# Loads by tile and half, second operands in PSUM, and a split exponential made by ScalarE in a cross-attention and FFN block

## The chip, the cores and the metric

The kernel runs on 8 cores of one Trainium2 chip. Each core computes 512 of the 4096 tokens and holds a copy of all weights; no core talks to another. The metric is the device time of the slowest core in microseconds (us), the median of several runs. PE is TensorE, DVE is VectorE, ACT is ScalarE, POOL is GpSimd and SP is SyncE, which issues DMAs and waits.

## The reference

For x of 4 x 1024 x 256 and a context of 4 x 77 x 256, all float32:

```
h   = layernorm(x)                                     # over 256, eps 1e-5
Q,K,V = h@Wq.T+bq, ctx@Wk.T+bk, ctx@Wv.T+bv            # 16 heads of 16
x   = x + (softmax(Q K^T / 4) V) @ Wo.T + bo
u   = layernorm(x)
f   = gelu(bq3(u) @ bq3(w_fc).T + b_fc)                # 256 -> 1024
out = x + bq3(f) @ bq3(w_proj).T + b_proj              # 1024 -> 256
```

`bq3` is a block quantisation: each block of 32 neighbours of the contraction axis shares the exponent of its largest magnitude, and mantissas are rounded to 3 bits. It is applied to the weights, to the second LayerNorm's output and to the GELU's output. The scores must be good to nearly float32, since a rounding that falls the other way moves a whole quantisation step.

## The kernel before, in words

A core has 4 token tiles of 128 rows (`NT`), two halves of 256 tokens (`u`), and 77 keys per head. Everything is written out by hand: each engine has one list of calls (the blocks `sync`, `gpsimd`, `tensor`, `scalar`, `vector`), executed in order, and semaphores join the lists. An instruction that waits therefore holds back all that stands behind it on its engine. There is no planner.

**Loads.** SP issues x for tiles 0 and 1 (`x0`), Wk, x for tiles 2 and 3 (`x1`), Wq, `sel`, Wv, the two halves of w_fc (`wf0`, `wf1`), Wo and `fold` (L248). It then waits for `bias_parts` on POOL and issues three small copies that lay the bias parts out in rows (L253), then w_proj (L254), and at the end the four output tiles. ACT's queue issues the context, the float32 constants `c32`, two bias tensors and the bf16 constants `c16`.

**First LayerNorm and Q, K.** DVE takes moments (L957, L962) and adds eps (L967), POOL raises to -0.5 (`root1`, L268), DVE centres (L943), PE transposes (L403) and ACT copies to `xnT` (L765). K is projected from the context (L395), Q per half and per 128 columns (L414); both are split in a bf16 high part and a remainder. The high part of K is spread into per-head blocks `kb_hi`, for the first 128 columns by DVE (L1098), for the second by POOL (L293). The low parts are spread by POOL (L300).

**Row maxima.** `max_scores` (PE, L442) computes approximate scores from the high parts in eight pieces per half, `maxima` (DVE, L984) takes the maximum of each, `max_transpose` (PE, L448) turns the eight results and ACT copies them to `maxT`. `weight_block_max` (DVE, L946), `weight_scale` (L1058) and `weight_magnitudes` (L950) make the quantisation magnitudes of half a weight tensor; they stand between the maxima in DVE's list. POOL rounds quarters of the weights with them by an addition and a subtraction (L324, L327).

**Scores and probabilities.** A half has ten score units (`scores`, L466 to L469), two to a PSUM bank, so five fills; banks 2 and 3 alternate, and a fill waits for the exponential of the fill two before it. `exp` (ACT, L792) writes each fill to `prob` in SBUF as float32. For the first three fills of each half (`SPLIT`) the probabilities are used as two bf16 parts. The high part `p_hi` is no copy: it is the upper 16 bits of `prob`, read with a stride. The low part is `prob` minus `p_hi`, by DVE (`p_low`, L977), with both inputs in SBUF. `pv` (PE, L491 to L500) multiplies with V.

**Second LayerNorm, quantised FFN.** After the output projection (L521) DVE adds the residual (L1002), takes moments (L1006, L1010) and adds eps (L1014); POOL computes the root (L268) and its multiple (L286); ACT centres and divides; DVE makes block magnitudes `x_mag` (L946, L1024, L950). Tiles 0 and 1 are rounded by POOL (L334, L336), tiles 2 and 3 by DVE (`add_x` L1038, `round_x` L1043). PE transposes `xq` (L550), ACT copies it (L801), PE runs the first FFN matmul (L565, L567), ACT applies GELU to `hid` (L813). DVE makes the block magnitudes of `hid` (L946, L1076, L950) from halves of 512 columns (`hid_block_max`), for the last tile with a separate scale and exponent for each half. POOL and DVE share the addition that rounds (`rounded_hid`, L226): `POOL_BLOCKS` blocks of 32 columns on POOL, the others on DVE. What this addition leaves in excess is taken out in the second FFN matmul by one more contraction chunk: ACT spreads the magnitudes behind the rounded values (`mag_spread`, L826), PE transposes them alone (`added_transpose`, L589) and ACT copies them alone (`added_copy`, L831), beside the transposes and copies of the eight data chunks (L602, L835). `ffn2` (L610, L611, L614) uses PSUM banks 0 and 1 in turn and DVE adds the last residual (L1102).

## Time and profile before

| | us |
|---|---|
| median of 3 runs (lowest, highest) | 68.86 (68.76, 70.39) |
| the profiled execution | 68.74 |
| its span on the slowest core, core 3 | 67.2 |
| spans of the eight cores | 64.5 to 67.2 |
| busy: PE, DVE, POOL, ACT | 55.2, 51.2, 38.8, 36.0 |

The span runs from the first to the last instruction of a core; the profiled execution's time is 1.5 us more than the span. All rows below are of core 3 unless they say otherwise, with times from the start of its span. A busy time is no measure of what an engine contributes to the end: PE and DVE are both busy for most of the span, and what counts is where one waits for the other. A duration that varies between instructions of the same shape is a hint that something outside the instruction held it.

### The profile page before, as it was taken

To read this page: it belongs to the slowest core of one execution; us is meant where nothing else is said; L and a number is where in the kernel's file an instruction comes from. 1 tells how busy PE (TensorE), PEld (TensorE's weight loads), DVE (VectorE), ACT (ScalarE), POOL (GpSimd) and SP (SyncE) were. 2 spreads that over 40 slices of the span, in tenths; PEclk is the share of its full clock that TensorE was granted. 3 is DMA by queue.
4 is the path that set the end of the run, shared out by engine and by line. 5 is a ranking of instruction groups with operands and counts; after the bars stand their busy time and mean duration, and the time that the engine had idled before them with its cause. 6 is when DMAs were issued, how large, how long until landed. Compare 5 with 4: busy or idle time off the path is not lost.

```text
span 67.2 us, 1665 instructions; the slowest of 8 cores (64.5 to 67.2 us)
## 1 busy us (share of the span) xinstructions
PE 55.2 (82%) x463; PEld 39.8 (59%) x463; DVE 51.2 (76%) x126; ACT 36.0 (54%) x76; POOL 38.8 (58%) x58
## 2 busy tenths in 40 slices
PE   0899019997999979989999999999898759894930
PEld 0333019764777748669999798966362235774820
DVE  2810646968997999998999667688989999999230
ACT  0070206129046874353335969589977839965800
POOL 4200051979708999996859986978740718671000
PEclk9999999559999999999999999999999999999999
DMA  0296999860039400000000000000000000002222
GB/s 0 66 148 177 333 280 182 324 244 2 4 80 395 166 0 5 0 0 5 10 0 0 0 0 0 0 10 0 0 5 0 0 0 0 0 10 78 78 78 78
DMA packets 2744, 4.63 MB, mean 69 GB/s; under 512 B 658, under 2 KB 1568, under 8 KB 2608
## 3 DMA queue, kind: packets, MB, share of 16 engines
q1 hardware_dynamic: 2132, 4.31, 21.1%
q10 hardware_dynamic: 604, 0.23, 1.7%
q8 instruction: 4, 0.07, 0.4%
q14 instruction: 4, 0.03, 0.1%
HBM read 4.00 MB, written 0.52 MB: 67 GB/s over the span
## 4 chain that ended last, share of the span: by engine, by line
PE 58%; DVE 13%; issue 9%; DMA 9%; ACT 4%; POOL 1%; DVEq 0%; ACTq 0%; POOLq 0%
DMA x_in<-x 9%; PE ps L414 8%; PE ps L521 5%; PE ps L491 5%; PE ps L442 4%; PE ps L534 3%; PE ps L466 3%; PE ps L614 3%; DVE h_mag L946 2%; PE ps L468 2%; PE ps L469 2%; PE ps L467 2%; DVE xq L1043 2%; DVE hq L226 2%; PE ps L567 2%
## 5 line engine op out<-in xcount | busy, mean ns | idle before, releaser
L268 POOL TENSOR_TENSOR rstd<-mv,neg_half 128x1 f32<-128x1 f32 (+1 forms) x6 | 3.6, 604 | 9.6 <-DVE mv L967 8.4
L792 ACT ACTIVATE prob<-ps 128x512 f32<-128x512 f32 x10 | 6.0, 598 | 5.8 <-PE ps L469 5.6
L226 POOL TENSOR_TENSOR hq<-hid,h_mag 128x768 bf16<-128x768 f32 (+1 forms) x4 | 5.5, 1372 | 5.7 <-DVE h_mag L950 5.7
L984 DVE TENSOR_REDUCE neg_max<-ps 128x4 bf16<-128x308 f32 x16 | 6.9, 470 | 1.2 <-PE ps L442 1.2
L977 DVE TENSOR_TENSOR p_lo<-prob 128x512 bf16<-128x512 f32 x6 | 7.2, 1193 | 0.0
L388 PE MATMUL ps<-idle 128*128 128x512 bf16 x16 | 5.0, 478 | 1.9 <-DVE idle L1115 1.9
L324 POOL TENSOR_TENSOR wf_nat<-wf_nat,w_mag 128x512 f32<-128x512 f32 x4 | 4.6, 1158 | 2.2 <-DVE w_mag L950 2.2
L414 PE MATMUL ps<-xnT,wqT 128*128 128x256 f32 x16 | 5.8, 516 | 0.0
L466 PE MATMUL ps<-q_hi,kb_hi 128*128 128x256 bf16 x20 | 5.4, 272 | 0.0
L835 ACT ACTIVATE hqT<-ps 128x512 bf16<-128x512 bf16 x8 | 4.7, 601 | 1.4 <-PE ps L602 1.4
L469 PE MATMUL ps<-maxT,sel 128*128 128x256 bf16 x20 | 5.5, 273 | 0.0
L468 PE MATMUL ps<-q_hi,kb_lo 128*128 128x256 bf16 x20 | 5.5, 272 | 0.0
L467 PE MATMUL ps<-q_lo,kb_hi 128*128 128x256 bf16 x20 | 5.4, 272 | 0.0
L946 DVE TENSOR_REDUCE h_mag<-hid 128x16 f32<-128x512 f32 x8 | 5.2, 675 | 0.0
L324 POOL TENSOR_TENSOR wp_nat<-wp_nat,w_mag 128x512 f32<-128x512 f32 x4 | 4.6, 1157 | 1.0 <-DVE w_mag L950 1.0
L813 ACT ACTIVATE hid<-ps 128x512 f32<-128x512 f32 x8 | 4.7, 601 | 0.9 <-PE ps L567 0.9
L327 POOL TENSOR_TENSOR wf_q<-wf_nat,w_mag 128x512 bf16<-128x512 f32 x4 | 4.5, 1114 | 0.9 <-POOL wf_nat L324 0.5
L442 PE MATMUL ps<-kb_hi,q_hi 128*128 128x256 bf16 (+1 forms) x32 | 4.1, 233 | 0.9 <-DVE neg_max L984 0.5
L327 POOL TENSOR_TENSOR wp_q<-wp_nat,w_mag 128x512 bf16<-128x512 f32 x4 | 4.5, 1114 | 0.6
L567 PE MATMUL ps<-wfT,xqT 128*128 128x512 bf16 x16 | 4.8, 378 | 0.0
L614 PE MATMUL ps<-wpT,hqT 128*128 128x256 bf16 x32 | 4.6, 272 | 0.0
L780 ACT ACTIVATE q_hi<-ps,b_in 128x256 bf16<-128x256 f32 x4 | 1.9, 476 | 5.1 <-PE ps L414 5.1
(136 smaller groups left out, 160.9 us busy)
## 6 DMA issues: line engine op xcount, KB each, us to landing
wf_nat<-w_fc SPq DMA_DIRECT2D x2, 512.0 KB, 10.0
wp_nat<-w_proj SPq DMA_DIRECT2D x1, 1024.0 KB, 5.3
x_in<-x SPq DMA_DIRECT2D x2, 256.0 KB, 6.4
out<-y SPq DMA_DIRECT2D x4, 128.0 KB, 1.8
wkT<-wk SPq DMA_DIRECT2D x1, 256.0 KB, 6.5
wqT<-wq SPq DMA_DIRECT2D x1, 256.0 KB, 7.3
wvT<-wv SPq DMA_DIRECT2D x1, 256.0 KB, 7.8
woT<-wo SPq DMA_DIRECT2D x1, 256.0 KB, 10.1
```

Source lines behind the costliest of these rows:

```text
L226: return engine.tensor_tensor(hq[:, t, cols].rearrange("p (b k) -> p b k", k=BLK), hid[:, t, cols].rearrange("p (b k) -> p b k", k=BLK), h ...
L324: g.tensor_tensor(w, w, m, ALU.add).then_inc(s_wadd, 1)
L327: g.tensor_tensor(dst, w, m, ALU.subtract).then_inc(s_wq, 1)
L414: i = mm(ps[:, Q0 + n, 0:HALF], wqT[:, k, n * P:(n + 1) * P], xnT[:, k, half(u)], start=(k == 0), stop=(k == KC - 1))
L442: last = mm(dst[:, :, keys], q_hi[:, c // 2, tok(2 * u + i)], k[:, 4 * (c % 2):4 * (c % 2) + 4, :], start=True, stop=True)
L466: mm(dst, kb_hi[:, g, cols], q_hi[:, g, half(u)], start=True, stop=False)
L467: mm(dst, kb_hi[:, g, cols], q_lo[:, g, half(u)], start=False, stop=False)
L468: mm(dst, kb_lo[:, g, cols], q_hi[:, g, half(u)], start=False, stop=False)
L469: i = mm(dst, sel[:, at:at + P], maxT[:, half(u)], start=False, stop=True)
L614: i = mm(dst, hqT[:, t, m, :], wpT[:, m, :], start=False, stop=(m == MC - 1))
L977: v.tensor_tensor(p_lo[:, u, units, :], prob[:, u, units, :], p_hi[:, u, units, :], ALU.subtract).then_inc(s_plo, 1)
L984: v.tensor_reduce(neg_max[:, 2 * u + i, 4 * c:4 * c + 4], ps[:, max_bank(u, s), 0:4 * KEYS].rearrange("p (h k) -> p h k", h=4), AX.X, ALU. ...
```

## The change

- **Loads.** x comes as tile 0, tile 1 and tiles 2 and 3 together; Wk and Wq come in halves of 128 output columns, in the order x0, x1, wk0, wq0, wk1, wq1, x23, wv. All weights of the FFN, `sel`, Wo and `fold` are issued behind the bias rows. The float32 constants are no longer loaded: `c16` comes first on ACT's queue and ACT widens it (`widen_constants`). The bias input is third on that queue, no longer last.
- **First LayerNorm.** One tile, one tile, two tiles. Tiles 2 and 3 come between the first maxima; their transposes use banks 6 and 7. Both high parts of K are spread by POOL, and POOL's `bias_parts` moves ahead of that. PE takes `max_scores(0, 2)` and `(0, 3)` ahead of the transposes of tiles 2 and 3. `weight_block_max(0, 0)` moves two maxima back.
- **Exponential fills.** Six of the ten fills (three of each half) stay in PSUM: `exp` writes over its own bank. ACT then makes `p_hi` as a copy to SBUF (`p_high`), and DVE's `p_low` reads PSUM and `p_hi`. The fills use five banks for half 0 and reuse them for half 1.
- **Magnitudes.** `scaled` and `exponent` work on three rows with one spare column, from one tensor to another, where the old ones worked in place on one row. For tiles 2 and 3 of the second LayerNorm the magnitudes are written to PSUM (`own_mag`). The GELU's second half of tiles 2 and 3 is written over its PSUM bank. The last tile has one scale and one exponent. POOL takes 16 blocks of tile 2 instead of 24.
- **Magnitudes transposed with the activations.** They stand ahead of the rounded values in `hq`, so that the transposes of a tile are 5 and 4 chunks with 2 copies. `added_transpose` and `added_copy` are gone. `ffn2` waits for the copy ahead of its bias matmul, and its outputs use banks 0, 1, 2 and 4.
- **Small operations.** eps of the second LayerNorm is added on POOL, inside `root`. The ones of `v_rest` are written once by POOL (in `value_ones`), no longer by DVE (L1113).

The diff, cut to its core:

```diff
+LN1_TILES = [[0], [1], [2, 3]]
+POOL_BLOCKS = [24, 24, 16, 16]
...
+        prob = sb("prob", [P, NH, UNITS - 2 * SPLIT, HALF])
+        p_hi = sb("p_hi", [P, NH, 2 * SPLIT, HALF], BF16)
...
+        X_BANKS = [SC0, SC0 + 1, PV0, PV0 + 1]
...
+        FILL_BANKS = [2, 3, 0, 1, 2, 4, 5, 3, 2, 4]
+        Y_BANKS = [Y0, Y0 + 1, F1_0, F1_0 + 2]
...
+            return ps[:, F1_0 + 2 * (t % 2) + 1, :] if f and t in IN_PSUM else hid[:, t, f * 512:(f + 1) * 512]
...
+            for name, dst, src in (("x0", x_in[:, 0, :], x[:, 0, :]), ("x1", x_in[:, 1, :], x[:, 1, :]),
+                                   ("wk0", wkT[:, 0], wk[:, 0]), ("wq0", wqT[:, 0], wq[:, 0]), ("wk1", wkT[:, 1], wk[:, 1]), ("wq1", wqT[:, 1], wq[:, 1]),
+                                   ("x23", x_in[:, 2:4, :], x[:, 2:4, :]), ("wv", wvT[:, :, :], wv)):
...
             for n in range(3):
                 sp.dma_start(b_rows[n:n + 1, :].rearrange("o (m n) -> o m n", m=BIAS_ROWS), b_part[n][:, :]).then_inc(ld_rows, 16)
+            for name, dst, src in (("wf0", wf_nat[:, 0:HID], w_fc[:, 0:HID]), ("sel", sel[0:H, :], select), ("wf1", wf_nat[:, HID:], w_fc[:, HID:]),
+                                   ("wo", woT[:, :, :], wo), ("fold", fold[:, :], fold16)):
+                sp.dma_start(dst, src).then_inc(ld[name], 16)
...
+                var = mv[:, t:t + n, 1]
+                roots[0] += 1
+                g.tensor_scalar(var, var, EPS, None, ALU.add).then_inc(s_eps, 1)
+                pool.wait_ge(s_eps, roots[0])
                 g.tensor_tensor(rstd[:, t:t + n], mv[:, t:t + n, 1], neg_half[:, 0:n], ALU.pow).then_inc(done, 1)
...
             root1(0)
+            root1(1)
+            bias_parts()
+            k_high_blocks(0)
+            root1(2)
+            k_high_blocks(1)
             value_ones()
-            root1(1)
-            k_high_blocks()
-            bias_parts()
             k_low_blocks()
...
+                if n % 2 == 0 and FILL_BANKS[fill] in FILL_BANKS[:fill]:
+                    before = fill - 1 - FILL_BANKS[:fill][::-1].index(FILL_BANKS[fill])
+                    if before % 5 < SPLIT:
+                        pe.wait_ge(s_plo, SPLIT * (before // 5) + before % 5 + 1)
+                    else:
+                        pe.wait_ge(s_exp, before + 1)
+                elif n % 2 == 0 and FILL_BANKS[fill] < 2:
+                    pe.wait_ge(s_qlo, G * NH)
+                dst = ps[:, FILL_BANKS[fill], (n % 2) * HALF:(n % 2 + 1) * HALF]
...
+                if n == 0 and f == 0:
+                    pe.wait_ge(s_exp, 5 * NH)
...
-            def added_transpose(t):
-                pe.wait_ge(s_hext, t + 1)
...
+                dst = ps[:, Y_BANKS[t], 0:D]
+                pe.wait_ge(s_hTc, 2 * t + f + 1)
                 if f == 0:
-                    pe.wait_ge(s_9Tc, t + 1)
+                    if t == 0:
+                        pe.wait_ge(s_wsc, 1)
+                    elif t == 1:
+                        pe.wait_ge(s_x1, NT)
+                    else:
+                        pe.wait_ge(s_gelu, 2 * t + 1)
...
+            q_minus_high(0, 1)
+            max_scores(0, 2)
+            max_scores(0, 3)
             x_transpose(2)
             x_transpose(3)
-            q_minus_high(0, 1)
-            for s in range(2, 5):
-                max_scores(0, s)
+            max_scores(0, 4)
...
+            def widen_constants():
+                act.wait_ge(ld["c16"], 16)
+                a(c32[:, :], c16[:, 0:C32], ACT.Copy).then_inc(s_const, 1)
+                a(neg_ident[:, :], ident_bf, ACT.Copy, scale=-1.0).then_inc(s_const, 1)
...
+                dst = bank if f < SPLIT else prob[:, u, at:at + 2, :].rearrange("p a n -> p (a n)")
+                a(dst, bank, ACT.Exp, scale=DH ** -0.5).then_inc(s_exp, 1)
+            def p_high(u, f):
+                act.wait_ge(s_exp, 5 * u + f + 1)
+                a(p_hi[:, u, 2 * f:2 * f + 2, :].rearrange("p a n -> p (a n)"), ps[:, FILL_BANKS[5 * u + f], :], ACT.Copy).then_inc(s_phi, 1)
...
+            def scaled(dst, m, *how):
+                return v.tensor_scalar(thin(dst), rows(m), *how)
+            def exponent(dst, m):
+                return v.tensor_scalar(rows(dst).bitcast(I32), thin(m).bitcast(I32), EXPONENT, HALF_BIT, ALU.bitwise_and, ALU.bitwise_or)
...
+                dve.wait_ge(s_phi, SPLIT * u + f + 1)
                 units = slice(2 * f, 2 * f + 2)
-                v.tensor_tensor(p_lo[:, u, units, :], prob[:, u, units, :], p_hi[:, u, units, :], ALU.subtract).then_inc(s_plo, 1)
+                v.tensor_tensor(p_lo[:, u, units, :], ps[:, FILL_BANKS[5 * u + f], :].rearrange("p (a n) -> p a n", a=2), p_hi[:, u, units, :], ALU.subtract).then_inc(s_plo, 1)
...
-            def ln2_add_eps(t):
-                dve.wait_ge(s_mean2, t + 1)
-                v.tensor_scalar(mv2[:, t, 1:2], mv2[:, t, 1:2], EPS, None, ALU.add).then_inc(s_mv2, 1)
...
+            def own_mag(t):
+                return ps[:, HT0 + t % 2, 0:NB + 1]
...
-            def k_high_blocks():
-                dve.wait_ge(ld["c16"], 16)
-                dve.wait_ge(s_khi, 1)
-                for dst, keys in blocks_of(kb_hi, 0):
-                    v.tensor_tensor(dst, *masked(k_hi[:, 0, keys]), ALU.mult).then_inc(s_kb[0], 1)
...
-                    v.tensor_copy(v_rest[:, :, :, 2 * DH + i], mask.unsqueeze(1).to_broadcast([P, G, GH // 2])).then_inc(s_vr, 1)
...
             ln1_stats(0)
             ln1_moments(0)
             ln1_add_eps(0)
-            ln1(0)
             ln1_stats(1)
             ln1_moments(1)
             ln1_add_eps(1)
-            k_high_blocks()
+            ln1(0)
+            ln1(1)
             k_low(0)
+            ln1_stats(2)
+            ln1_moments(2)
+            ln1_add_eps(2)
             k_low(1)
-            ln1(1)
             maxima(0, 0)
             maxima(0, 1)
+            ln1(2)
+            maxima(0, 2)
+            maxima(0, 3)
             weight_block_max(0, 0)
-            maxima(0, 2)
+            maxima(0, 4)
             weight_scale(0, 0)
-            for s in range(3, 8):
+            for s in range(5, 8):
...
-            hid_scale(3, 0)
-            hid_scale(3, 1)
-            hid_magnitudes(3, 0)
-            hid_magnitudes(3, 1)
-            residual2(0)
+            hid_scale(3)
+            hid_magnitudes(3)
             round_hid(2)
             round_hid(3)
```

## Rows read from the trace of the kernel before

**Rows 1.** The page's fourth part: shares of the chain that ended last, core 3.

```profile
PE 58%; DVE 13%; issue 9%; DMA 9%; ACT 4%; POOL 1%; DVEq 0%; ACTq 0%; POOLq 0%
```

**Rows 2.** Waits of PE: line, who released it, us in total, times, longest.

```profile
PE ps L403 <- DVE xn L943: 3.0, 1, 3.0
...
PE ps L550 <- DVE xq L1043: 1.4, 2, 1.1
PE ps L602 <- DVE hq L226: 0.9, 1, 0.9
PE ps L442 <- DVE neg_max L984: 0.5, 1, 0.5
PE ps L448 <- DVE neg_max L984: 0.5, 1, 0.5
```

**Rows 3.** Timeline of DVE, two-input operations on SBUF: start, us, line, out<-in, shapes.

```profile
28.64 0.76 DVE L977 TENSOR_TENSOR p_lo<-prob 128x512 bf16<-128x512 f32 x1
33.28 1.53 DVE L977 TENSOR_TENSOR p_lo<-prob 128x512 bf16<-128x512 f32 x1
50.37 0.41 DVE L1043 TENSOR_TENSOR xq<-xn,x_mag 128x256 bf16<-128x256 f32 x1
52.88 1.40 DVE L1043 TENSOR_TENSOR xq<-xn,x_mag 128x256 bf16<-128x256 f32 x1
59.99 1.70 DVE L226 TENSOR_TENSOR hq<-hid,h_mag 128x256 bf16<-128x256 f32 x2
```

**Rows 4.** Timeline of DVE, operations with one tensor input, all in SBUF.

```profile
22.81 0.31 DVE L1113 COPY v_rest<-c 128x8 f32<-128x8 f32 x1
23.23 0.89 DVE L1113 COPY v_rest<-c 128x8 f32<-128x8 f32 x1
58.79 0.62 DVE L1076 TENSOR_SCALAR h_mag<-h_mag 128x16 f32<-128x16 f32 x2
```

**Rows 5.** Timeline of POOL: two roundings, one small product, the K spread.

```profile
26.35 1.04 POOL L324 TENSOR_TENSOR wf_nat<-wf_nat,w_mag 128x512 f32<-128x512 f32 x1
28.81 1.49 POOL L324 TENSOR_TENSOR wf_nat<-wf_nat,w_mag 128x512 f32<-128x512 f32 x1
41.43 0.19 POOL L286 TENSOR_TENSOR rstd_pow<-rstd,pow_col 128x1 f32<-128x1 f32 x1
12.14 1.42 POOL L293 TENSOR_TENSOR kb_hi<-k_hi,c 128x512 bf16<-128x512 bf16 x2
```

**Rows 6.** Timelines of DVE and POOL at the start, idle time ahead in brackets.

```profile
6.97 0.75 DVE L957 BATCH_NORM_STATS2 stats<-x_in 128x6 f32<-128x256 f32 x2 [3.36 <-DMA x_in<-x]
8.50 0.71 POOL L268 TENSOR_TENSOR rstd<-mv,neg_half 128x2 f32<-128x2 f32 x1 [6.33 <-DVE mv L967]
```

**Rows 7.** SP's timeline, then the page's DMA issues with KB and us to landing.

```profile
15.46 2.50 SPq L253 DMA_DIRECT2D b_rows<-b_part  x3
...
wf_nat<-w_fc SPq DMA_DIRECT2D x2, 512.0 KB, 10.0
wp_nat<-w_proj SPq DMA_DIRECT2D x1, 1024.0 KB, 5.3
```

**Rows 8.** Timelines of DVE and PE between 16 and 21 us.

```profile
16.11 1.21 DVE L946 TENSOR_REDUCE w_mag<-wf_nat 128x32 f32<-128x1024 f32 x1
17.70 2.26 DVE L984 TENSOR_REDUCE neg_max<-ps 128x4 bf16<-128x308 f32 x5
...
20.32 0.28 PE L448 MATMUL ps<-c,neg_max 128*128 128x128 bf16 x2
```

**Rows 9.** The page's fifth part, ACT's exponentials; then ACT's timeline.

```profile
L792 ACT ACTIVATE prob<-ps 128x512 f32<-128x512 f32 x10 | 6.0, 598 | 5.8 <-PE ps L469 5.6
...
54.90 0.38 ACT L801 ACTIVATE xqT<-ps 128x256 bf16<-128x256 bf16 x1 [1.46 <-PE ps L550]
```

**Rows 10.** Core 1's span and clock; one stretch of core 3 by engine.

```profile
core 1: 66.9 us, clock 1.000
...
11.70:15.10 3.40, 3.40 (x12) 2.48 (x12) 2.81 (x6) 0.75 (x2) 2.98 (x7) 0.54 0.77 282
```

More of the change, by code:

```diff
@@ L55 @@
 MC = HID // P
+H_CHUNKS = [range(0, 1 + MC // 2), range(1 + MC // 2, 1 + MC)]
+WB = MC * D // BLK // 2
 WARM = 16
@@ L66, with xattn_ffn @@
 DVE_X = [2, 3]
-POOL_BLOCKS = [24, 24, 24, 16]
+LN1_TILES = [[0], [1], [2, 3]]
+POOL_BLOCKS = [24, 24, 16, 16]
+IN_PSUM = [2, 3]
 POW_F32 = 2.0 ** (23 - 1 - M_BITS + 1)
 POW_BF16 = 2.0 ** (7 - M_BITS)
-assert 0 < REST <= SLOT and GH * SLOT == P and HB * SUB == P
+assert (WB + 1) % 3 == 0 and (NB + 1) % 3 == 0 and HB == WB and 0 < REST <= SLOT and GH * SLOT == P and HB * SUB == P
 CTX_COLS = KEYS
-ID32, RMASK = 0, P
+RMASK = P
 C32 = P + GH + 2
-ID16, HMASK = 0, P
+HMASK = C32
 FOLD_AT = P - P // MC
-NEG_ID = P + GH
-C16 = NEG_ID + P
+C16 = C32 + GH
 FOLD_COLS = 2 * P - P // MC
-def xattn_ffn(nc, x, ctx, wk, wq, wv, wo, bias, row_bias, w_fc, w_proj, const32, const16, fold16, select, out):
+def xattn_ffn(nc, x, ctx, wk, wq, wv, wo, bias, row_bias, w_fc, w_proj, const16, fold16, select, out):
     es = ExitStack()
@@ L121, in xattn_ffn @@
         wp_nat = sb("wp_nat", [P, KC * HID])
-        w_mag = [sb(f"w_mag{n}", [P, MC * D // BLK]) for n in range(2)]
+        w_max = [sb(f"w_max{n}", [P, 2, WB + 1]) for n in range(2)]
+        w_thin = [sb(f"w_thin{n}", [P, 2, 3, (WB + 1) // 3 + 1]) for n in range(2)]
+        w_mag = [sb(f"w_mag{n}", [P, 2, WB + 1]) for n in range(2)]
         wf_q = sb("wf_q", [P, MC, D], BF16)
@@ L313, in value_ones @@
             def value_ones():
-                pool.wait_ge(ld["c32"], 16)
+                pool.wait_ge(s_const, 1)
                 g.tensor_copy(v_main[:, :, 2 * DH:], parity.unsqueeze(1).to_broadcast([P, PAIRS, 2])).then_inc(s_zero, 1)
+                for n in range(G):
+                    g.tensor_copy(v_rest[:, n, :, 2 * DH:], row_mask.rearrange("p (j i) -> p j i", i=2)).then_inc(s_zero, 1)
             quarters = [0]
@@ L413, in q_project @@
                 for k in range(KC):
[L414 removed]
+                    i = mm(ps[:, Q0 + n, 0:HALF], wqT[:, n, k, :], xnT[:, k, half(u)], start=(k == 0), stop=(k == KC - 1))
                 i.then_inc(s_q, 1)
@@ L757, in _ @@
             a = nc.scalar.activation
-            for name, dst, src in (("ctx", ctxT[:, :, :], ctx), ("c32", c32[:, :], const32), ("bias", b_in[:, :, :], bias), ("c16", c16[:, :], const16),
-                                   ("bf", b_f[:, :], row_bias)):
+            for name, dst, src in (("c16", c16[:, :], const16), ("ctx", ctxT[:, :, :], ctx), ("bf", b_f[:, :], row_bias), ("bias", b_in[:, :, :], bias)):
                 act.dma_start(dst, src).then_inc(ld[name], 16)
@@ L876, in _ @@
             exp(0, 0)
+            p_high(0, 0)
             values_rest_high()
-            for f in range(1, 4):
-                exp(0, f)
+            exp(0, 1)
+            p_high(0, 1)
+            exp(0, 2)
+            p_high(0, 2)
+            exp(0, 3)
             max_copy(1)
             exp(0, 4)
-            for f in range(4):
+            for f in range(SPLIT):
                 exp(1, f)
+                p_high(1, f)
+            exp(1, 3)
             attn_copy(0)
@@ L1049, in weight_block_max @@
             def weight_block_max(n, f):
-                blocks, cols = weight_half(f)
                 dve.wait_ge(ld["wp" if n else f"wf{f}"], 16)
-                done["w", n, f] = step(block_max(w_mag[n][:, blocks], (wf_nat, wp_nat)[n][:, cols]))
+                done["w", n, f] = step(block_max(w_max[n][:, f, 0:WB], (wf_nat, wp_nat)[n][:, weight_half(f)]))
             def weight_scale(n, f):
+                if n == 0 and f == 0:
+                    dve.wait_ge(s_spare, 4)
                 dve.wait_ge(s_dve, done["w", n, f])
-                m = w_mag[n][:, weight_half(f)[0]]
@@ L1058, in weight_scale @@
-                done["ws", n, f] = step(v.tensor_scalar(m, m, TINY, POW_F32, ALU.max, ALU.mult))
+                done["ws", n, f] = step(scaled(w_thin[n][:, f], w_max[n][:, f, :], TINY, POW_F32, ALU.max, ALU.mult))
             def weight_magnitudes(n, f):
                 dve.wait_ge(s_dve, done["ws", n, f])
-                exponent(w_mag[n][:, weight_half(f)[0]]).then_inc(s_wmag, 1)
+                exponent(w_mag[n][:, f, :], w_thin[n][:, f]).then_inc(s_wmag, 1)
             def hid_block_max(t, f):
@@ L1078, in hid_magnitudes, with hid_scale @@
-            def hid_magnitudes(t, f):
-                dve.wait_ge(s_dve, done["hs", t, f])
-                exponent(hid_part(t, f)).then_inc(s_hmag, 1)
+                done["h", t, f] = step(block_max(h_max[:, t, f * HB // 2:(f + 1) * HB // 2], hid_half(t, f)))
+            def hid_scale(t):
+                dve.wait_ge(s_dve, done["h", t, 1])
+                done["hs", t] = step(scaled(h_thin[:, t], h_max[:, t, :], TINY, POW_BF16, ALU.max, ALU.mult))
+            def hid_magnitudes(t):
+                dve.wait_ge(s_dve, done["hs", t])
+                exponent(h_mag[:, t, :], h_thin[:, t]).then_inc(s_hmag, 1)
@@ L1277, in chunks, with halves @@
         return laid(w.reshape(KC, P, -1).transpose(1, 0, 2))
+    def halves(w):
+        return laid(w.reshape(KC, P, G, P).transpose(1, 2, 0, 3))
     x, ctx = np.asarray(x).reshape(CORES, P, NT, D), np.asarray(ctx_1024)
```

234 lines of the change are left out of this document (107 added, 127 removed).

## The prediction

> **What bounds the kernel now.** I read the chain of waits first. PE holds 58% of it and DVE 13% [rows 1]. So PE is the nearest thing to a bound, and a faster DVE helps only where PE stands still for it. The list of PE's waits says where that is once the loads are in: for `xq` 1.4 us in two waits, for `hq` 0.9, for a row maximum 0.5 twice [rows 2]. That is 3.3 us out of a span of 67.2.
>
> Next I asked why DVE is late in those four places, and read its timeline for operations of one shape with different durations. `p_lo` takes 0.76 us once and 1.53 another time, `xq` 0.41 and 1.40, and two `hq` additions take 1.70 together [rows 3]. The copy into `v_rest` takes 0.31 and 0.89, a pair of `h_mag` scales 0.62 [rows 4]. In each long case POOL is busy at the same time, and POOL's roundings stretch as well, 1.04 against 1.49 us [rows 5]. Reductions do not stretch: five maxima run at 0.45 us each, and a reduction of 1024 columns takes 1.21 while POOL spreads the low part of K beside it [rows 8]. DVE and POOL hold each other up on something that only some operations need.
>
> At the start, DVE waits 3.36 us for x [rows 6]. On core 3 the clock of TensorE also lies at 0.54 of full from 11.7 to 15.1 us, about the level of 1.2 GHz, [rows 10], and PE had stood for 3.0 us before its first transpose [rows 2].
>
> **The change part by part**, against the profiled execution's 68.74 us (span 67.2, 1.54 outside it; the median of the runs is 68.86, 0.12 more).
>
> *Loads up to the first transposed maxima: -0.4.* In the chain before, x lands at 6.97 us [rows 6] and the maxima are transposed at 20.32 [rows 8]. Two tiles of 128 KB have as many bytes as the old first load, so the second tile lands as before. From there to the end of POOL's root it was 2.2 us [rows 6]; tile 0 now goes through DVE ahead of that, so 1.7. The queue of K, Q and maxima starts 1 to 2.5 us earlier, since Wk and Wq are used by halves, both `kb_hi` spreads are on POOL, and PE may lose its stretch of slow clock. But it then meets a load that was early before and is late now. `wf0` is issued behind the bias rows. POOL's `bias_parts` took 1.8 us, from the end of the K spread at 13.56 [rows 5] to 15.4, and the three row copies hold SP for 2.50 [rows 7]. Root at 8.7, parts at 10.6, rows until 13.2, then `wf0`. It took 10.0 us to land when it shared a full queue, while 1024 KB alone took 5.3 [rows 7]; for 512 KB alone I take 3.6 (bounds 3.0 and 5.3). It lands at 16.8, while DVE has done four maxima by about 15.2. DVE then has `weight_block_max` (1.21), four maxima at 0.45 each and a scale in front of `max_transpose`: 16.8 + 1.2 + 1.8 + 0.1 = 19.9 against 20.32. The bounds are -1.9 (the load is no wait) and +1.3 (it takes 5.3). Behind the waiting DVE stand `maxima(0, 4)` and with it all of PE's scores. POOL's spreads cost it 1.42 for the second half of `kb_hi` too [rows 5], and `k_low_blocks` ends near 17.5, covered until `scores(0, 0)`. ACT's widening and the four new memsets lie in the wait for x and cost nothing; without that cover they would be about 0.7 and 0.4.
>
> *From the maxima to the end of attention: -1.3.* DVE loses both copies into `v_rest` (1.2 us), and two `p_lo` before the second `max_transpose` fall to about 0.7. That is the value for a PSUM input: the trace has none of 512 columns, and 0.76 is the nearest row (bounds 0.65 and 1.53). PE's two waits for maxima (1.0) go, and some smaller holes between its `pv` pieces. Ends 0 and -1.6; the list names no other before the FFN [rows 2], so nothing more is to be had. What is late next there is PE itself. `p_high` adds six ACT operations. An exponential takes 0.60 [rows 9], and I take the same for the copy; ACT idles 5.8 us before its exponentials [rows 9], which covers 3.6. Cost nothing, ends 0 and +0.6 (once the latency of a copy). Writing over one's own bank is not in the trace; bounds 0.60 and 1.2 for an operation, and even at 1.2 ACT has room. Five banks for fills take away waits of PE, never add one that is late: fill 9 waits for a `p_lo` over 1 us old.
>
> *Second LayerNorm: 0.* DVE loses four eps additions, POOL gains them at about 0.19 each [rows 5] and a semaphore between. PE's list of waits has none in this stretch [rows 2], so I count nothing; ends 0 and +1.2 (0.3 four times, if the root is the last to come).
>
> *First FFN matmuls: -1.4.* `round_x` with the magnitudes in PSUM falls from 1.40 to 0.41 [rows 3], and `xq` was all that PE waited for, 1.4 us [rows 2]. ACT stood 1.46 us for the same reason before it copied `xqT` [rows 9]. With that gone ACT's chain of GELUs is late next. Ends 0 and -1.7.
>
> *Tail: -1.0.* PE's wait for `hq` goes (0.9). One scale and one exponent less for the last tile, 0.3, and `residual2(0)` no longer stands before the rounding. Four separate transposes and four ACT copies go, and `ffn2` waits for one copy more before its bias matmul: some 0.2 either way. From there PE is full. Ends -0.4 and -1.4.
>
> Sum: -0.4 - 1.3 - 1.4 - 1.0 = -4.1, so **64.6 us**.
>
> *A rule weighed.* DVE's durations differ only for operations with two SBUF tensors or for small scalings and copies, beside POOL, and never for reductions [rows 3 to 5]. The Trainium skill (SBUF — State Buffer, Who interferes with whom) says that a DVE instruction with two SBUF inputs, or in a two-port mode, shares one port pair with GpSimd under an exclusive lock, and that one with at most one SBUF input outside these modes does not contend. The trace agrees, with 0.76 and 1.53 us for `p_lo`. By that rule every stretch above goes and the sum is -4.1; by the rows alone, which show no PSUM operand in such an operation, half of it may stay, which is the first rival.
>
> **The rivals.**
>
> *Half comes back as other waits.* Every engine's list is fixed, and a DVE that is early meets the next wait: an ACT copy, POOL's `hq`, a root with its eps. For it: an ACT copy stands ahead of nearly every matmul group of the FFN. Against: the four waits name DVE alone. The first term at 0.4 as it is, the others halved (0.5, 0.7, 0.5): 68.74 - 2.1 = 66.6.
>
> *The clock falls in the new hole.* PE has little to do between its last Q projection near 17.5 and 19.9 while DVE waits for `wf0`. A stretch as in [rows 10], 3.4 us near half clock, on work that fills PE costs 1.7: 66.3. For it: core 3's clock fell after a hole of 3.0. Against: the new hole is shorter, and core 1, whose span is only 0.3 us shorter, kept its clock [rows 10]. The Trainium skill (TensorE: Matmul & The Clock Gate, What's actually happening) has the clock fall after idling and rise with activity, which fits what core 3 shows.
>
> *The change doesn't do what it says.* The shared resource isn't left by reading PSUM or by rows of odd count; `p_lo` stays at 1.2 on average and `xq` at 1.4. Then only the removed copies, scales and eps count, -0.4 and -0.9, and the extra step of the high part adds 0.6: 68.0.
>
> *Slower: `wf0` comes very late.* If it lands as it did before, 10.0 us after its issue [rows 7], because eight cores fetch all FFN weights at the same moment, it is there at 23.2 and DVE transposes at 26.3, 6.0 later than before. With -3.7 behind it that is 71.0. It decides from a landing after about 22 us on. For it: the row is of this very load. Against: w_proj, twice the size, landed in 5.3 with the queue empty, as it will be here.
>
> **How the numbers follow.** Forecast 64.6 with 0.60 (its own range 63.0 to 66.0), half back 66.6 with 0.17, clock 66.3 with 0.10, no effect 68.0 with 0.08, slower 71.0 with 0.05. The bounds of the load term reach to 63.1 downwards; upwards the range takes in the two middle rivals, so 62.9 to 66.9. A measurement of this kernel tells about 2%, 1.4 us, from no change. Faster by that means below 67.4: 0.87. Within it lies the case without effect: 0.08. Slower: 0.05.
>
> **What would show it.** Right: PE's waits for `xq`, `hq` and the two maxima gone or under 0.2; all `p_lo` within 0.1 of 0.7; both `xq` of DVE at 0.4 to 0.5; POOL's weight roundings all near 1.05; a DVE wait of 1 to 2 us for `wf0` ahead of a `weight_block_max`; `max_transpose` near 20. Wrong: `p_lo` still spread over 0.8 to 1.5; PE waiting for ACT behind `p_high`; the first `max_transpose` after 21, or before 18.5; half clock after 17 us; a PE wait for POOL's `hq` in the tail that eats what DVE gave.

## The result, and the profile after

The changed kernel takes **71.47 us** (median of 4 runs, 71.22 to 71.96), the kernel before in the same comparison 69.62 us (4 runs, 68.76 to 70.41). The ratio is 1.041, with a 95% interval of 1.031 to 1.051. It is slower, where I had forecast 64.6 us. The profiled execution takes 71.96 us, its longest span is 70.4, so 1.54 us lie outside the span, as before.

The first view is the list of cores of the changed kernel.

```profile
core 0: 63.7 us, clock 1.000
core 1: 69.7 us, clock 0.948
core 2: 70.4 us, clock 0.951
core 3: 64.6 us, clock 1.000
...
core 5: 68.1 us, clock 0.975
core 6: 69.5 us, clock 0.949
core 7: 63.8 us, clock 1.000
```

Four cores need 63.7 to 64.6 us (core 4 has 64.2), the others 68.1 to 70.4. Before, all spans lay between 64.5 and 67.2. So the change made some cores faster and others slower, and the time is that of the slowest. In each pair (0 and 1, 2 and 3, 4 and 5, 6 and 7) one core is quick.

Core 2 is the slowest. Its waits, by engine, line, releaser, us in total, times and longest:

```profile
DVE w_max L993 <- DMA wf_nat<-w_fc: 4.7, 1, 4.7
...
PE ps L485 <- DVE neg_max L1040: 3.9, 1, 3.9
...
PE ps L638 <- ACT hq L874: 0.7, 1, 0.7
...
PE ps L638 <- POOL hq L247: 0.5, 1, 0.5
...
PE ps L451 <- ACT xnT L802: 0.5, 1, 0.5
...
PE ps L612 <- ACT xqT L849: 0.5, 1, 0.5
```

The waits of [rows 2] for `xq`, for DVE's `hq` and for the maxima of the attention stage are gone, as forecast. In their place PE waits for ACT and POOL in the same two stages, and for 3.9 us for the last maxima of the first half, which DVE could not make while it stood 4.7 us for `wf_nat`. The timelines of SP, DVE and PE on core 2 show it (start, us, engine, line, what, idle time ahead):

```profile
11.04 2.50 SPq L272 DMA_DIRECT2D b_rows<-b_part  x3
13.59 0.53 SPq L275 DMA_DIRECT2D wf_nat<-w_fc  x1
...
20.66 1.22 DVE L993 TENSOR_REDUCE w_max<-wf_nat 128x32 f32<-128x1024 f32 x1 [4.71 <-DMA wf_nat<-w_fc]
...
22.27 1.24 DVE L1040 TENSOR_REDUCE neg_max<-ps 128x4 bf16<-128x308 f32 x3
...
23.66 0.37 PE L485 MATMUL ps<-c,neg_max 128*128 128x128 bf16 x2 [3.92 <-DVE neg_max L1040]
```

The bias rows take SP the 2.50 us that I had counted, and `wf0` leaves at 13.59 instead of my 13.2. But it lands at 20.56 (the chain of waits gives the transfer 6.97 us), where I had 16.8. Everything behind it in DVE's list comes late, and `max_transpose` is at 23.66 instead of 20.32 [rows 8].

The hole has a second price. Stretches of core 2 and, in a fence of its own, of core 3 beside it (from:to, us, busy us and count of PE, PEld, DVE, ACT and POOL, granted clock, DMA share, GB/s):

```profile
16.00:18.00 2.00, 1.50 (x13) 1.23 (x11) 0.00 (x0) 0.55 (x2) 2.00 (x4) 1.00 0.99 189
21.00:23.00 2.00, 0.00 (x0) 0.00 (x0) 2.00 (x5) 0.00 (x0) 0.00 (x0) 0.90 1.01 352
22.60:29.40 6.80, 5.74 (x28) 4.16 (x29) 4.18 (x13) 2.77 (x7) 4.81 (x5) 0.50 0.28 115
```

```profile
16.00:18.00 2.00, 2.00 (x21) 1.52 (x19) 1.46 (x2) 0.90 (x2) 0.57 (x2) 1.00 0.93 299
```

PE does nothing from 21 to 23 us, and from 22.6 to 29.4 the granted clock is 0.50, the level of 1.2 GHz, on work that fills PE. From `max_transpose` to the end of the last `y` core 2 takes 44.58 us, core 3, at full clock all the way, 42.82: by this comparison the clock costs 1.76. Core 3 is the slowest of the four quick ones in this stretch, as its DVE waits once more for a load in it:

```profile
20.97 1.22 DVE L993 TENSOR_REDUCE w_max<-wf_nat 128x32 f32<-128x1024 f32 x1 [1.48 <-DMA wf_nat<-w_fc]
```

Cores 0, 4 and 7 take 42.53, 42.43 and 42.40 us. Against them the clock costs 2.05 to 2.18.

DVE's two-input operations on core 2, each group with us busy and mean ns of one:

```profile
L1033 DVE TENSOR_TENSOR p_lo<-ps,p_hi 128x512 bf16<-128x512 f32 x6 | 4.0, 675 | 0.6 <-ACT p_hi L841 0.6
...
L247 DVE TENSOR_TENSOR hq<-ps,h_mag 128x512 bf16<-128x512 f32 x2 | 1.3, 686 | 0.0
...
L1100 DVE TENSOR_TENSOR xq<-xn,ps 128x256 bf16<-128x256 f32 x2 | 0.8, 410 | 0.0
```

No long ones are left beside [rows 3]; POOL's weight roundings all take 1.05 us, against 1.49 at worst in [rows 5].

**Where the time went.** Against 68.74 us: the first maxima are transposed 3.34 us later, the clock costs 1.76, and what follows is 1.9 shorter (44.72 us before on core 3, 42.82 now). 68.74 + 3.34 + 1.76 - 1.90 = 71.94, measured 71.96. The sum must close, as its terms are differences between readings of these traces: it divides the time and proves none of its parts. With core 0, 4 or 7 in core 3's place the clock takes 2.05 to 2.18 and what follows is 2.19 to 2.32 shorter.

### The profile page after: what moved, and what is told of

It is laid out like the page before. It is cut to its first block, busy times and chain, and to the rows that moved or that the text cites. A ratio compares the mean times of both kernels' runs of the same rounds, so it can differ in the third digit from the quotient of the medians.

```text
span 70.4 us, 1679 instructions; the slowest of 8 cores (63.7 to 70.4 us)
## 1 busy us (share of the span) xinstructions
PE 55.8 (79%) x462; PEld 40.6 (58%) x463; DVE 43.2 (61%) x121; ACT 39.7 (56%) x80; POOL 39.6 (56%) x67
## 4 chain that ended last, share of the span: by engine, by line
PE 45%; DMA 18%; issue 10%; ACT 7%; DVE 5%; POOL 5%; SPq 4%; DVEq 0%; POOLq 0%; ACTq 0%
DMA wf_nat<-w_fc 10%; DMA x_in<-x 8%; PE ps L534 5%; PE ps L655 4%; PE ps L564 4%; PE ps L509 4%; PE ps L510 4%; SPq L272 3%; PE ps L511 3%; PE ps L512 3%; PE ps L638 3%; PE ps L479 3%; PE ps L678 2%; ACT wpT L854 2%; POOL hq L247 2%
## 5 line engine op out<-in xcount | busy, mean ns | idle before, releaser
L879 ACT ACTIVATE hqT<-ps 128x640 bf16<-128x640 bf16 (+1 forms) x8 | 5.2, 649 | 1.5 <-PE ps L638 1.3
L510 PE MATMUL ps<-q_lo,kb_hi 128*128 128x256 bf16 x20 | 5.9, 294 | 0.0
L993 DVE TENSOR_REDUCE w_max<-wf_nat 128x32 f32<-128x1024 f32 x2 | 2.4, 1215 | 4.7 <-DMA wf_nat<-w_fc 4.7
L310 POOL TENSOR_TENSOR rstd<-mv,neg_half 128x1 f32<-128x1 f32 (+1 forms) x3 | 1.9, 627 | 6.1 <-DVE mv L1023 6.1
L451 PE MATMUL ps<-xnT,wqT 128*128 128x256 f32 x16 | 4.4, 396 | 0.6 <-ACT xnT L802 0.5
L423 PEld LDWEIGHTS ps<-idle 128*128 128x128 bf16 x16 | 1.9, 123 | 4.9 <-issue 4.3
L837 ACT ACTIVATE ps<-ps 128x512 f32<-128x512 f32 x6 | 3.5, 586 | 2.1 <-PE ps L512 2.1
L479 PE MATMUL ps<-kb_hi,q_hi 128*128 128x256 bf16 (+1 forms) x32 | 4.6, 258 | 0.1
L1033 DVE TENSOR_TENSOR p_lo<-ps,p_hi 128x512 bf16<-128x512 f32 x6 | 4.0, 675 | 0.6 <-ACT p_hi L841 0.6
L638 PE MATMUL ps<-c,hq 128*128 128x128 bf16 x36 | 3.3, 218 | 1.4 <-ACT hq L874 0.7
```

The lines of the kernel that those rows point to most:

```text
L423: mm(ps[:, PV0, :], idle[:, 0:P], idle[:, :], start=True, stop=True)
L479: last = mm(dst[:, :, keys], q_hi[:, c // 2, tok(2 * u + i)], k[:, 4 * (c % 2):4 * (c % 2) + 4, :], start=True, stop=True)
L510: mm(dst, kb_hi[:, g, cols], q_lo[:, g, half(u)], start=False, stop=False)
L638: i = transpose(ps_bf[:, HT0 + f, at:at + P], hq[:, t, m * P:(m + 1) * P], ident_bf)
```

## The experiments

Experiments 1 to 5 edit the changed kernel, 6 to 8 the kernel of experiment 1 ("wf early"), 9 and 10 that of experiment 8, and 11 the kernel before. Experiments 6, 7 and 8 ran twice (67.78 and 69.28 us), once (69.01) and once (68.89), and are read by the stages of one execution alone. Stage times come from one core each, at full clock in these stages. The attention stage runs from the first `max_transpose` to the first `ffn1` matmul, the FFN stage from there to the end of the last `y`:

| kernel, core | attention | FFN | both |
|---|---|---|---|
| before, core 3 | 26.98 | 17.74 | 44.72 |
| changed, core 3 | 26.22 | 16.60 | 42.82 |
| wf early, core 1 | 25.81 | 16.63 | 42.44 |
| magnitudes in SBUF, core 7 | 25.81 | 17.43 | 43.24 |
| probabilities in SBUF, core 2 | 25.80 | 16.63 | 42.43 |
| added block last, core 2 | 25.81 | 16.29 | 42.10 |

In the last four rows the cores repeat within 0.15 us. In the first two they don't: in the changed kernel core 3 is up to 0.42 above the other quick ones, and in the kernel before, cores 5 and 6 need 44.1 us for both stages, as PE waits there for `xq` 0.7 us instead of 1.4.

**1. The weights early again.**

```diff
-            sp.wait_ge(s_bpart, 4)  ... three b_rows ...
-            wf0, sel, wf1, wo, fold
+            wf0, wf1                      # right behind wv
+            sp.wait_ge(s_bpart, 4)  ... three b_rows ...
+            sel, wo, fold
```

> The changed kernel with the two halves of w_fc issued right behind Wv, ahead of the wait for the bias parts. Theory (the late load is the loss): wf0 lands before 15 us on every core, DVE's wait ahead of its first weight_block_max is under 0.5 us, the first max_transpose is at 17.5 to 18.5 us on the slow cores (23.7 now), no half clock after 15 us, and the time is 64 to 65.5 us. Rival (the load's delay only moves): the bias rows queue behind w_fc, PE waits for them ahead of the V projections, max_transpose stays after 20 us, and the time is 67 to 69 us.

68.85 us (5 runs, 68.58 to 70.31) against 70.26 for the kernel before in this comparison, and 71.47 for the change as it was. `wf0` lands at 12.4 to 14.6 on all cores and DVE waits for it nowhere. So the place of two loads costs the change some 2.6 us (3.3 by the ratios of the medians to the kernel before, which was 0.6 slower in this comparison), and with it goes the loss against the kernel before. But the 64 to 65.5 of the theory is not reached: five cores have spans of 62.7 to 64.5, the slowest 67.0. `max_transpose` is at 18.1 us on the quick cores, but at 22.4 on the slowest, where the second x tile lands at 7.99 us and the clock is halved from 11.1 to 14.5. Two other cores have half clock until 19.7 and 21.6 us, which the theory had ruled out.

**2. w_proj held back** until DVE has made the first weight magnitudes.

```diff
+            sp.wait_ge(s_wmag, 1)
             sp.dma_start(wp_nat[:, :], w_proj)
```

> The changed kernel with w_proj issued only once DVE has made the first magnitudes of w_fc. Theory A (w_proj, issued 2.5 us behind wf0 here and on the neighbouring core, shares the transfer and stretches it): wf0 lands 4.0 to 4.5 us after its issue on every core instead of 7.0 on the slow ones, max_transpose at about 21 us, 67.5 to 69 us. Theory B (it is the neighbour's w_fc and the start of the queue that stretch it, not w_proj): the landing stays at 6.5 to 7 us, and so does the time, 71 to 72 us.

71.09 us (70.54 to 71.64), ratio to the kernel before 1.026 with 1.009 to 1.043, not told apart from the 1.041 of the changed kernel. On six cores `wf0` lands 3.9 to 4.5 us after its issue, but on core 0 it takes 6.55 and on core 7 6.24, with no w_proj under way. So w_proj isn't needed to make it late. What goes with it is the neighbour's lead, each core's times counted from the start of its own span: cores 0 and 7 issue `wf0` 0.99 and 0.59 us later than the cores beside them, and in the two pairs without a late landing the issues are less than 0.1 us apart.

**3. The maxima first**, `weight_block_max(0, 0)` behind all eight.

```diff
-            weight_block_max(0, 0)
             maxima(0, 4)
-            weight_scale(0, 0)
             for s in range(5, 8):
                 maxima(0, s)
+            weight_block_max(0, 0)
+            weight_scale(0, 0)
```

> The changed kernel with the first weight_block_max moved in DVE's list behind the last maximum of half 0; loads unchanged. If what costs is that the maxima stand behind the waiting reduction, the first max_transpose comes at 17.5 to 18.5 us although wf0 lands at 20.5 as before; the wait then falls on the first maximum of half 1 and PE gets two score fills done meanwhile: 68.5 to 70 us. If the wait costs the same wherever it stands, 71 to 72 us.

69.43 us (10 runs), ratio 0.999 with 0.991 to 1.008. `wf0` still lands between 15.4 and 20.8, but `max_transpose` is at 17.8 to 20.0 on every core. What cost the start was the order of DVE's list as much as the load: the maxima stood behind it. The late weights then hold later work, and three cores fall to half clock at 23.6 to 25.6 us.

**4. The hole filled** with sixteen idle matmuls ahead of `max_transpose(0)`.

```diff
             values_main()
+            for _ in range(WARM):
+                mm(ps[:, PV0 + 1, :], idle[:, 0:P], idle[:, :], start=True, stop=True)
             max_transpose(0)
```

> The changed kernel with 16 matmuls on the idle operand (3.4 us at full clock) put ahead of the first max_transpose, where PE stands for 3.9 us on the slow cores. They compute nothing that is used. If half clock from 22.8 to 27.7 us is a loss of its own, the clock of the slow cores stays at 1.0 after 20 us and the time falls by 1.2 to 1.8 us, to 69.7 to 70.3 us. If the clock's stretch is hidden behind DVE, or falls anyway, 71 to 72 us. Cores whose hole is shorter than 3.4 us become slower but are not the slowest.

71.3 us (69.81 to 72.58), ratio 1.012 with 0.987 to 1.036: unclear as a time, since the fill itself delays the quick cores to 21.3 and more. As a look at the clock it is plain. Core 3 of this run, with `wf0` landed at 21.69, in one stretch:

```profile
25.00:30.00 5.00, 5.00 (x48) 4.21 (x46) 3.94 (x11) 4.10 (x10) 4.70 (x5) 1.00 0.12 51
```

PE issues 48 matmul records at clock 1.00 where core 2 of the changed kernel has 29 at 0.56 in the same stretch, and from `max_transpose` to the end of the last `y` it takes 42.3 us, as every core of this run does, against 44.58. So the half clock costs about 2 us, and idle work in the hole keeps it away.

**5. Everything behind `wf0` held** until it has landed on this core (changed kernel).

```diff
+                if name == "sel":
+                    sp.wait_ge(ld["wf0"], 16)
                 sp.dma_start(dst, src).then_inc(ld[name], 16)
```

> The changed kernel, with every load behind wf0 (sel, wf1, wo, fold, w_proj) held until this core's own wf0 has landed. Theory A, the FFN weights of the core next to it stand in front of wf0: wf0 then shares the engines with nothing but the neighbour's wf0, lands within 5.2 us of its issue on all eight cores (the changed kernel: 4.2 to 4.5 on the leading core of a pair, 6.5 to 7.0 on the other), the longest DVE wait for it falls from 4.7 to 3 us or less, and the first max_transpose is at 21.8 us at the latest, where it was 23.66. Theory B, two first halves of 512 KB alone fill the shared engines: landings of 6 us and more stay, and max_transpose stays above 22.5 on some core. By A about 70, by B 71.5.

`wf0` lands 3.8 to 4.95 us after its issue on all eight cores; nowhere 6 or more, as the second theory wants. That holds in three pairs with a lead of 1.2 to 1.8 us too. On core 5, the second of the pair with the longest lead:

```profile
13.96 0.55 SPq L277 DMA_DIRECT2D wf_nat<-w_fc  x1
...
18.93 1.22 DVE L995 TENSOR_REDUCE w_max<-wf_nat 128x32 f32<-128x1024 f32 x1 [0.60 <-DMA wf_nat<-w_fc]
```

So it is the transfers issued behind it, on the two cores of a pair, that make it late on one of them. The edit doesn't part the core's own from the neighbour's; the pairs without a lead in experiments 2 and 4, where each core's own loads followed its `wf0` as before and neither was late, point to the neighbour's. The time is no better, 73.16 us (3 runs), as my expectation forgot the next load: `wf1` now waits its turn, and once `max_transpose` is done (22.05 us on core 5, past the bound of 21.8, its `wf0` having been issued as late as 13.96) DVE stands for that instead:

```profile
25.37 1.22 DVE L995 TENSOR_REDUCE w_max<-wf_nat 128x32 f32<-128x1024 f32 x1 [3.49 <-DMA wf_nat<-w_fc]
```

**6. Magnitudes and GELU outputs back in SBUF**, on wf early.

```diff
-IN_PSUM = [2, 3]
+IN_PSUM = []
-                return ps[:, HT0 + t % 2, 0:NB + 1]
+                return x_mag[:, t, :]
```

> The kernel with both halves of w_fc issued ahead of the bias wait (wf early), and in it one part undone: the magnitudes of x tiles 2 and 3 in SBUF and both halves of the GELU output of tiles 2 and 3 in SBUF, as before. It is read by stages on cores at full clock, where the kernel with wf early alone takes 42.4 us from the first max_transpose to the end of y, and 16.6 of it from the first ffn1 matmul to the end of y. Theory, the shared resource of DVE and POOL is left by an operand in PSUM: xq on DVE goes back from 0.4 to over 1.0 us in at least one of two, the two-input hq of 512 columns from 0.69 to over 1.2, PE waits for xq again, and the stage takes 17.6 or more, total 43.4. Rival, PE's new waits for ACT and POOL set the stage: at most 0.4 us more.

The durations come back (core 7, DVE's groups):

```profile
L247 DVE TENSOR_TENSOR hq<-hid,h_mag 128x512 bf16<-128x512 f32 x2 | 2.1, 1117 | 0.0
L1101 DVE TENSOR_TENSOR xq<-xn,x_mag 128x256 bf16<-128x256 f32 x2 | 1.8, 906 | 0.0
```

PE's wait comes back with them, in the list of waits of the same core:

```profile
PE ps L596 <- DVE xq L1101: 0.9, 1, 0.9
```

The FFN stage takes 17.43 us instead of 16.63. That lies between the two theories, nearer to the first: these operands in PSUM, magnitudes and GELU outputs together, are worth 0.8 us, on all eight cores.

**7. Exponentials back in SBUF**, the high part a view of them, ScalarE's six copies gone, on wf early.

```diff
-        p_hi = sb("p_hi", [P, NH, 2 * SPLIT, HALF], BF16)
+        p_hi = prob[...].bitcast(BF16)[..., 1]
-                dst = bank if f < SPLIT else prob[...]
+                dst = prob[:, u, 2 * f:2 * f + 2, :].rearrange("p a n -> p (a n)")
-                v.tensor_tensor(p_lo[...], ps[:, FILL_BANKS[5 * u + f], :]..., p_hi[...], ALU.subtract)
+                v.tensor_tensor(p_lo[...], prob[:, u, units, :], p_hi[...], ALU.subtract)
```

> The kernel with wf early, and in it one part undone: exponentials of the split fills go to SBUF, the high part is the upper half of the stored float, so ScalarE's six copies fall away, and p_lo reads two SBUF operands as before. The ten fills keep their five banks. Theory, the second operand in PSUM earned the attention stage its gain: p_lo spreads again from 0.76 to 1.5 us, and the stretch from the first max_transpose to the first ffn1 matmul, 25.8 us with wf early, takes 26.6 or more. Rival, ScalarE's copies cost what DVE won: it stays within 0.3 of 25.8.

The rival's number holds. `p_lo` spreads again, on core 2 from 0.68 to 1.49 us, and it changes nothing:

```profile
L1029 DVE TENSOR_TENSOR p_lo<-prob 128x512 bf16<-128x512 f32 x6 | 6.4, 1070 | 0.0
```

DVE loses 2.4 us on six operations and the attention stage stays at 25.80. The high part by ScalarE together with `p_lo` from PSUM earns nothing. Whether ScalarE's copies ate the gain, as the rival has it, or PE would not have felt it anyway, one run can't part: the edit also lets PE refill a bank as soon as its exponential is done, where it waited for `p_lo`.

**8. The added block last**, on wf early.

```diff
-                    pe.wait_ge(s_hext, t + 1)
-                for m in chunks:
+                for m in list(chunks[1:]) + [0] if f == 0 else chunks:
+                    if m == 0:
+                        pe.wait_ge(s_hext, t + 1)
```

> The kernel with wf early, and in each first group of hq transposes the added block (the spread magnitudes that ScalarE writes) is transposed last, with PE's wait for it only there. Theory, the merged transpose turned the old wait for hq into one for ScalarE's spread: PE's wait of 0.7 us for it goes, the wait for POOL's hq may take up to half of it, and the stage from the first ffn1 to the end of y, 16.6 us, takes 16.1 to 16.3. Rival, the hole moves behind, to the ScalarE copy of the transposes: 16.5 to 16.7.

The first theory holds: PE's wait of 0.7 us for ACT's `hq` is gone, the one for POOL's is 0.4, and the FFN stage takes 16.29 us. A third of a microsecond of the forecast's tail had gone into the merged transpose's wait.

**9. ctx behind the bias loads**, on the added block last.

```diff
-("c16", ...), ("ctx", ...), ("bf", ...), ("bias", ...)
+("c16", ...), ("bf", ...), ("bias", ...), ("ctx", ...)
```

> The kernel with wf early and the added block last, with ScalarE issuing the load of ctx behind the row bias and the column bias instead of ahead of them. On the core of a pair that comes second, x tile 1 lands at 7.0 to 8.0 us with two tiles of x, ctx and c16 of both cores in front; on the first core at 4.1 to 5.7. Theory, bytes in front decide when the second x tile lands: with 79 KB of ctx of both cores moved behind it, it lands 0.5 to 1 us earlier on the second core of a pair (under 7.0), and that core's span falls by as much: about 68.0. Rival, keys now wait for ctx, and the first cores lose 0.5 us while the slowest stays: 68.9.

67.14 us (4 runs, 65.44 to 67.61) against 69.73, without an interval. x tile 1 lands at 4.2 to 6.0 us on all cores, where the later one of each pair had 6.8 to 7.7 in experiment 8: bytes in front decide it, more than the theory asked. In the profiled execution seven cores have spans of 61.5 to 62.8. Core 0 has 66.0: PE waits there 1.2 us for ctx, which is the rival's wait, and meets half clock at 11.5.

**10. x tiles 2 and 3 early**, on the added block last.

```diff
+            x23 loaded ahead of wk1 (was behind wq1)
-            k_low(0); ln1_stats(2); ln1_moments(2); ln1_add_eps(2); k_low(1)
-            maxima(0, 0); maxima(0, 1); ln1(2)
+            ln1_stats(2); ln1_moments(2); ln1_add_eps(2); k_low(0); k_low(1)
+            ln1(2); maxima(0, 0); maxima(0, 1)
-            k_high_blocks(0); root1(2)
+            root1(2); k_high_blocks(0)
```

> The kernel with wf early and the added block last, with x tiles 2 and 3 loaded ahead of the second halves of Wk and Wq, their moments ahead of k_low(0) in DVE's list, their root ahead of the first spread of K on POOL and their centring ahead of maxima(0, 0). Theory, on the slowest core PE's waits of 1.2 to 2.1 us for xn of tiles 2 and 3 call down the second stretch of half clock (at 18 us on the slowest cores of the last two profiles): the waits fall under 0.3 us, max_transpose on the slowest core comes at 21.5 or earlier instead of 22.4 to 23.1, fast cores stay at 17.5 to 18.5, and the time is 67.5. Rival, the order of DVE moves the wait to the maxima: PE waits as long for neg_max, 68.9.

66.31 us (65.11 to 68.64), ratio 0.946 with 0.916 to 0.976. In the profiled execution no core has half clock before its last stores, the spans are 62.0 to 63.6 and `max_transpose` comes at 19.28 at the latest, well ahead of the 21.5 asked. PE no longer waits for DVE's `xn` of tiles 2 and 3. In its place it waits on five cores for POOL's spread of K, which now stands behind one root more, 0.2 to 1.7 us; on the quick cores `max_transpose` is up to 0.3 later than expected.

**11. The late load alone**, in the kernel before.

```diff
-            wf0, wf1, wo, fold behind wv
+            wf0, wf1, wo, fold behind the three b_rows
-            root1(0); value_ones(); root1(1); k_high_blocks(); bias_parts()
+            root1(0); bias_parts(); value_ones(); root1(1); k_high_blocks()
```

> The kernel before, with one part of the change alone: both halves of w_fc, wo and fold are issued behind the three bias rows, and POOL makes the bias parts right behind its first root, so that the rows leave as early as in the changed kernel. Theory, the late load is what made the change slow: wf0 is issued at 13 to 14 us, lands 6 us or more later on the second core of some pairs, DVE waits 3 us or more ahead of weight_block_max there, the first max_transpose is at 22.5 us or later and half clock follows it: ratio 1.03 to 1.06, 71 to 73 us. Rival, as predicted at first: it lands 3.6 us behind its issue, DVE waits 1.6, and the ratio stays within 0.99 to 1.01.

77.64 us (77.47 to 77.99) against 69.73, ratio 1.121 with 1.109 to 1.132: twice the upper end of my theory's loss. Core 7 is the slowest. Its longest wait of DVE, and then one stretch of it:

```profile
DVE w_mag L947 <- DMA wf_nat<-w_fc: 6.1, 1, 6.1
```

```profile
17.00:31.00 14.00, 9.26 (x39) 6.01 (x40) 5.01 (x11) 2.53 (x7) 3.00 (x5) 0.51 0.54 175
```

Here `wf0` is issued at 15.3 and lands at 22.8; in the old order it stands in front of six of eight maxima, so PE stops too, and the clock is at 0.51 for 14 us. Part of it is my edit's own: the bias parts hold POOL, and DVE waits 1.9 us for roots. The changed kernel, with four maxima ahead of the load, had softened the same fault.

**12. Both load edits together** (9 and 10).

> The kernel with wf early, the added block last, x tiles 2 and 3 early (as in the run of that name) and ctx behind the two bias loads, together. Theory, the slowest core is the one whose second x tile and whose tiles 2 and 3 come late, and both edits take from that: x tile 1 lands by 6.0 us on all cores (5.4 to 7.5 with x tiles 2 and 3 early alone), no core has half clock before its last stores, spans lie within 1.5 us of each other, and the median is 64.5 to 66.0 us, ratio 0.92 to 0.95 against the kernel before. Rival, keys wait for a ctx that is now behind three more loads, PE's queue slips by 0.5 to 1 us on every core and the median stays at 66.3 or above.

**65.00 us** (7 runs, 64.65 to 65.69) against 70.25, ratio **0.932** with 0.926 to 0.939: faster than both kernels, and where the theory had it. Three steps of the theory were off. One x tile 1 lands at 6.23 us, the spans of the profiled execution lie 2.4 us apart instead of 1.5, and in the profiled execution, the slowest of the seven at 65.69, two cores wait for ctx and have half clock from 11.7 us. The wait of PE on one of them, core 5, whose span is 64.1 us:

```profile
PE ps L431 <- DMA ctxT<-ctx: 2.2, 1, 2.2
```

The rival's wait exists there, but it does not set the median.

## Why the prediction was wrong

**Loads up to the first transposed maxima: the step that failed.** Forecast -0.4, measured +3.34. The term that was mis-sized is the landing of `wf0`: 3.6 us after the issue, with bounds 3.0 and 5.3, measured 6.97. I had taken it from w_proj's 5.3 us [rows 7], which runs with an empty queue behind it, and called `wf0` "512 KB alone". It isn't alone: `sel`, `wf1`, wo, fold and w_proj follow within 2.6 us on the same core, and the neighbour does the same 1.6 us earlier. With those held back it lands in 3.8 to 4.95 us (experiment 5). The row with 10.0 us (the median of both halves, `wf0` alone 9.68) stood in the same group, and I kept it for a rival of 0.05 instead of making it the upper bound. The rest of the step was nearly right: rows of 2.50 us, `wf0` issued at 13.59, 3.1 us from landing to `max_transpose`. The earlier start that I counted on came to 0.65 us (the last Q projection on the slowest core ends at 19.04, before at 19.69).

**Clock.** The rival had it (halved after a hole, 1.7 us), with 0.10. It cost 1.76 to 2.18 on core 2, and four of eight cores had such a stretch after 21 us. I argued that the hole was shorter than the one of core 3 before; with `wf0` late it was not.

**The slower rival** named the right mechanism in the right place and asked for a landing after about 22 us. It decided already at 20.56, since it was priced without the clock and with -3.7 behind it instead of -1.9.

**From the maxima to the end of attention: -1.3.** Measured -0.76 in the changed kernel and -1.17 with the load out of the way. The size is right, one cause isn't: `p_lo` fell to 0.675 us as forecast (0.7), and experiment 7 shows that this earns nothing. What earned it, the copies off DVE, the five banks or something else, isn't shown: no run parts them.

**Second LayerNorm: 0.** No new wait of PE stands in the profile for this stretch; the additions of eps cost POOL 0.22 us each, where I had 0.19.

**First FFN matmuls and tail: -1.4 and -1.0.** Together -1.14 instead of -2.4 (against cores 5 and 6 of the kernel before, whose `xq` wait was shorter, only -0.7). Each wait that I counted went (1.4 and 0.9 us), and new ones for ACT and POOL took more than half of it back: 0.7 for the spread magnitudes, 0.5 for POOL's `hq`, 0.5 for `xqT`. That is the first rival, true for this half of the kernel. Experiments 6 and 8 give 0.8 us for the PSUM operands and 0.34 lost in the merged transpose. In a fixed list a wait is worth the distance to the next engine's readiness, not its own length.

**The rule weighed.** The Trainium skill (SBUF — State Buffer, Who interferes with whom) has a DVE instruction with at most one SBUF input, outside the two-port modes, not contend with GpSimd. The durations agree: with one operand in PSUM 0.675, 0.686 and 0.41 us, with both in SBUF 1.07, 1.12 and 0.91 on average (experiments 6 and 7). What did not follow from it is the time: of the 2.8 us that hung on this (the 4.1 less the 0.4 and 0.9 of the rival without effect), 0.8 is shown to come from it.

On cores that nothing disturbs the forecast looks nearly met: spans of 62.7 to 62.8 in experiment 1 mean 64.3 us. That is luck in good part. I took the 4.1 us off the time of core 3, which was disturbed: cores 0, 2, 5 and 7 of the same execution had spans of 64.5 to 65.3 and `max_transpose` at 18.0 to 18.5 us. Experiment 1 has it at 18.1 on its quick cores, so against those the edits bring nothing before `max_transpose` and about 2.1 us behind it (44.6 to 42.44), where I had forecast 3.7. And a program on eight cores is timed by its slowest, and I read its loads from one core.

## What to carry over

Price a load that is moved with everything issued behind it, on this core and on the core beside it, and look up its landing on all cores before and after. If an engine's list has other work that feeds TensorE, put that ahead of the first use of the load: that alone brought the slow kernel back to its old time. Then look at the slowest core first: half clock there costs as much as a good edit brings on all the others, and two reordered loads with their lists (experiments 9, 10 and 12) brought some 3.9 us (68.89, one run, to 65.00), the operands in PSUM 0.8.

## What the hardware showed that I had not expected

- **The two cores of a pair are not served alike.** From issue to landing `wf0` took, in the changed kernel, 4.25 and 6.89 us on cores 0 and 1, 6.97 and 4.42 on 2 and 3, 4.32 and 6.76 on 4 and 5, 6.49 and 4.41 on 6 and 7; the slower is always the one that issued later, by 1.1 to 1.6 us, if each core's times are counted from its own start. Where both issued within 0.2 us of each other (two pairs of experiment 2, two of experiment 4), both had it after 3.9 to 4.5. From 16 to 18 us core 2's DMA engines are busy for 0.99 of the time and move 189 GB/s, core 3's for 0.93 and 299, each window counted from its core's own start. The Trainium skill (HBM Reference, Specifications (TRN2)) has the cores of a pair share a memory stack, with about 358 GB/s for each; the trace agrees with the pairs, but core 2 gets little more than half of that while the two together move 488, so the measured figures decide. Why the later core loses so much stays open.
- **ScalarE works in place in PSUM at its usual speed**: an exponential from a bank into the same bank takes 586 ns, one into SBUF 596, a copy of the high part 597.
- **A hole of a few microseconds on one core costs about 2 us more than itself**, with half clock on the work behind it (1.76 to 2.18 in the changed kernel, 2.1 to 2.2 on the two slow cores of experiment 2 against five quick ones of the same execution).
